# Row spectra of image 0 copied by two engines, inverse products over 32 partitions

## What was changed

ScalarE copies only two of the four row groups of each product `q` of image 0, and VectorE copies the other two, with a semaphore of its own; TensorE waits for both. For rows 0 to 127 VectorE does so before any bank, for rows 128 to 255 after its work on banks 2, 4, 6 and 8. The inverse products of both images read 32 partitions of the spectra and of `ew` instead of 128. The clearing of partitions 32 to 127 of `gs` and `oc` is gone, with its waits. VectorE's `prepare` comes after bank 11 instead of ahead of bank 0.

```diff
@@ gpsimd
-                nc.gpsimd.memset(gs[C:2 * C], 0.0).then_inc(gs_cleared, 1)
-                pl.wait_ge(gs_cleared, 1)
-                nc.gpsimd.memset(spectra_of(0, 1)[C:2 * C], 0.0).then_inc(gs_cleared, 1)
-                pl.wait_ge(gs_cleared, 2)
-                nc.gpsimd.memset(spectra_of(0, 1)[2 * C:P], 0.0).then_inc(gs_cleared, 1)
-                pl.wait_ge(gs_cleared, 3)
@@ tensor, row_spectra
                     if q >= 3:
                         pe.wait_ge(g_copied, n * 16 + half * 8 + q - 2)
+                        if n == 0:
+                            pe.wait_ge(g_copied_dve, half * 8 + q - 2)
@@ tensor, inverse_bank
                 if g % (NGI // 2) == 0:
                     pe.wait_ge(g_copied, n * 16 + 8 * (g // (NGI // 2)) + 8)
+                    if n == 0:
+                        pe.wait_ge(g_copied_dve, 8 * (g // (NGI // 2)) + 8)
...
-                    ins = nc.tensor.matmul(yps[:, g % 3, r], spectra_of(n, g // (NGI // 2))[:, row:row + S], ew[:], start=True, stop=True)
+                    ins = nc.tensor.matmul(yps[:, g % 3, r], spectra_of(n, g // (NGI // 2))[0:C, row:row + S], ew[0:C], start=True, stop=True)
@@ tensor
-                pe.wait_ge(gs_cleared, 1)
-                pe.wait_ge(gs_ready, 1)
                 for g in range(NGI):
-                    if g == NGI // 2:
-                        pe.wait_ge(gs_cleared, 3)
                     inverse_bank(0, g)
@@ scalar, copy_spectra
-                    for o in range(4):
+                    for o in range(2 if n == 0 else 4):
                         ins = nc.scalar.activation(spectra_of(n, half)[0:C, :, 4 * q + o], spectra_ps(n, half, q)[C * o:C * (o + 1)], ACT.Copy)
@@ vector
-            if second:
-                v.memset(gs[2 * C:P], 0.0).then_inc(gs_ready, 1)
+
+            def copy_spectra(half, q0):
+
+                for q in range(q0, q0 + 2):
+                    dve.wait_ge(g_ready, half * 8 + q + 1)
+                    for o in range(2, 4):
+                        ins = v.tensor_copy(spectra_of(0, half)[0:C, :, 4 * q + o], spectra_ps(0, half, q)[C * o:C * (o + 1)])
+                    ins.then_inc(g_copied_dve, 1)
@@ vector, input_banks
+                    if second and n == 0 and g in (2, 4, 6, 8):
+                        copy_spectra(1, g - 2)
@@ vector
-            early = 0 if second else NG
+            early = 3 * NG if second else NG
+            if second:
+                for q in range(0, 8, 2):
+                    copy_spectra(0, q)
             input_banks(0, 0, 0, early)
             prepare(c)
             input_banks(0, 0, early, NGI)
```

More of the change, by code:

```diff
@@ L136, in conv_phase @@
         turned = sem("turned")
-        gs_cleared = sem("gs_cleared")
-        gs_ready = sem("gs_ready")
         xa_loaded = [xa0_loaded, [sem(f"xa_loaded1_{j}") for j in range(NCH)]]
@@ L159, in conv_phase @@
         g_copied = sem("g_copied")
+        g_copied_dve = sem("g_copied_dve")
         y_ready = sem("y_ready")
```

## What the kernel has to compute

```python
x = x + _L0_conv_ref(_gn(x), L0_conv_weight)                  # 3x3 convolution, binary weights
x = x + _L1_conv_ref(_gn(x), L1_conv_weights1, L1_conv_weights2)   # spectral, 16 x 16 modes
x = x + _L2_conv_ref(_gn(x), L2_conv_w1, L2_conv_b1, L2_conv_w2, L2_conv_b2)   # depthwise 3x3, predicted taps
x = x + _L3_conv_ref(_gn(x), L3_conv_W2, L3_conv_b2, L3_conv_W1, L3_conv_b1)   # row LSTM
...
def _L1_conv_ref(x, weights1, weights2):
    x_ft = jnp.fft.rfft2(x)
    corner = jnp.einsum('bixy,ioxy->boxy', x_ft[:, :, :m1, :m2], w1c)
    out_ft = out_ft.at[:, :, :m1, :m2].set(corner)
    return jnp.fft.irfft2(out_ft, s=(h, w))
```

## Where the time went without the edit

| what | value |
|---|---|
| median of 3 runs | 1362.2 us (1360.94 to 1418.85) |
| profiled execution, its own time | 1358.18 us |
| its span, slowest core (cores: 1343.5 to 1356.4) | 1356.4 us |
| mean granted TensorE clock of that core | 0.947 |
| busy: TensorE, VectorE, ScalarE, GpSimd | 83%, 53%, 40%, 33% |
| TensorE busy 5.6 of 14 us, second phase's opening | 340 to 354 us |
| convolution of image 0 under way | from about 410 us |

### One profiled run, no edit

One profiled execution on the slowest core, in us unless ns is written; L12 is line 12 of the kernel. 1 busy time (PEld: TensorE's weight loads), 2 busy tenths in 40 slices (PEclk: granted clock), 3 DMA queues, 4 the chain that ended last, 5 costly groups with the idle time before them and its releaser, 6 DMA issues.

```text
span 1356.4 us, 17987 instructions; the slowest of 8 cores (1343.5 to 1356.4 us)
## 1 busy us (share of the span) xinstructions
PE 1127.2 (83%) x6068; PEld 688.5 (51%) x6068; DVE 714.6 (53%) x2554; ACT 536.0 (40%) x1672; POOL 441.8 (33%) x412
## 2 busy tenths in 40 slices
PE   0199999463679999996999888789999999999992
PEld 0033333133453444332665555578887777766661
DVE  4345322265472655222444444567677777777772
ACT  0022222141725241221333333356666666665661
POOL 0111120000451101120273855445455444444432
PEclk9999999677788999998899999999999999998996
DMA  9999799597975444783799330030400402203004
GB/s 187 210 273 269 161 305 322 128 270 144 214 153 127 113 125 117 183 201 94 118 198 195 50 51 12 5 58 1 63 1 2 63 1 32 32 1 60 4 1 62
DMA packets 267212, 156.16 MB, mean 115 GB/s; under 512 B 158928, under 2 KB 258832, under 8 KB 267088
## 3 DMA queue, kind: packets, MB, share of 16 engines
q1 hardware_dynamic: 210096, 85.66, 33.0%
q10 hardware_dynamic: 46656, 35.27, 10.1%
q0 software_dynamic: 10368, 34.09, 9.5%
HBM read 70.30 MB, written 50.33 MB: 89 GB/s over the span
## 4 chain that ended last, share of the span: by engine, by line
PE 32%; DVE 9%; ACT 7%; issue 2%; POOL 0%; DMA 0%; SPq 0%; DVEq 0%; POOLq 0%
PE sums_ls L1237 15%; PE sums_ls L1193 9%; PE vals_ls L1158 8%; DVE hid_ls L1372 4%; ACT vals_ls L1285 4%; DVE vals_ls L1352 2%; DVE ig_ls L1357 2%; ACT vals_ls L1293 2%; DVE cell_ls L1362 2%; ACT hid_ls L1298 1%; ACT gate_ls L1289 1%; POOL chunk_ls L1432 0%; DMA st_ls<-stats 0%; DVE wx L1344 0%; DVE hid_ls L1375 0%
## 5 line engine op out<-in xcount | busy, mean ns | idle before, releaser
L360 PE MATMUL cps_l<-xb_l,wf_l 128*64 128x512 f32 x744 | 335.3, 605 | 0.0
L1237 PEld LDWEIGHTS sums_ls<-hid_ls,wh 128*128 128x128 f32 x1632 | 220.0, 193 | 173.8 <-DVE hid_ls L1372 67.9
L1237 PE MATMUL sums_ls<-hid_ls,wh 128*128 128x76 f32 (+28 forms) x1632 | 267.6, 287 | 45.5 <-DVE hid_ls L1372 24.9
L1158 PE MATMUL vals_ls<-ones_ls,wh 128*128 128x288 f32 (+11 forms) x816 | 257.1, 419 | 6.7 <-POOL ones_ls L1416 6.7
L1432 POOL TENSOR_SCALAR chunk_ls<-hid_ls 64x512 f32<-64x512 f32 (+15 forms) x98 | 135.9, 1386 | 341.1 <-DVE hid_ls L1372 172.0
L1193 PE MATMUL sums_ls<-img_ls,wx 128*128 128x104 f32 (+32 forms) x1036 | 229.3, 337 | 4.8 <-ACT vals_ls L1285 4.8
L508 ACT ACTIVATE oc_l<-cps_l,nb_l 128x512 f32<-128x512 f32 x128 | 87.7, 687 | 304.5 <-PE cps_l L360 240.4
L1285 ACT ACTIVATE vals_ls<-sums_ls,bias 128x76 f32<-128x76 f32 (+28 forms) x408 | 124.2, 304 | 201.7 <-PE sums_ls L1237 199.4
L1372 DVE SCALAR_TENSOR_TENSOR hid_ls<-gate_ls,vals_ls 64x93 f32<-64x93 f32 (+28 forms) x664 | 153.2, 231 | 81.3 <-ACT vals_ls L1293 77.8
L358 PE MATMUL cps_l<-xa,wf_l 128*64 128x512 f32 x384 | 179.5, 617 | 9.7 <-issue 9.3
L685 DVE BATCH_NORM_STATS2 ost_l<-oc_l 128x6 f32<-128x512 f32 x128 | 82.2, 684 | 176.8 <-ACT oc_l L508 176.2
(11 more groups left out here) (160 smaller groups left out, 902.5 us busy)
## 6 DMA issues: line engine op xcount, KB each, us to landing
x<-oc_l ACTq DMA_DIRECT2D x252, 128.0 KB, 2.9
xb_l<-xa POOLq DMA_DIRECT2D x64, 258.0 KB, 4.1
xb_l<-xa_l POOLq DMA_DIRECT2D x64, 258.0 KB, 4.0
out_dram<-chunk_ls SPq DMA_DIRECT2D x30, 512.0 KB, 9.5
img_ls<-x SPq DMA_DIRECT2D x16, 896.0 KB, 18.7
xa<-in_x_dram SPq DMA_DIRECT2D x32, 256.0 KB, 12.1
xa_l<-in_x_dram SPq DMA_DIRECT2D x32, 256.0 KB, 12.9
xa<-x SPq DMA_DIRECT2D x8, 1024.0 KB, 28.9
```

What stands on the lines that cost most here:

```text
L360: ins = nc.tensor.matmul(cps[2 * C:P, b], wf[u][:, dw], copy_b[:, :, dw:dw + W], **f)
L1158: nc.tensor.matmul(spare[:, 0:n], tile(wh, 1), ones[:].rearrange("p r w -> p (r w)")[:, 0:n], start=True, stop=True)
L1237: nc.tensor.matmul(to[k], tile(wh, k), hid[:, (t - 1) % RING, r0:r1], start=False, stop=True, skip_group_check=True).then_inc(sums_ready[k ...
```

## Expected

Bounds: ScalarE's 32 copies (12.5 us), then partly VectorE. First sum at 349.6 us plus 36.7 of VectorE work gives 386, plus 4 of gaps 390, 6 us before 396.1; hence 1355 us, range 1349 to 1361.

## Timing with the edit

The edit cost 1.4% of the run time.

The changed kernel takes 1378.95 us (median of 5 runs, 1376.11 to 1412.7) against 1360.94 us for the kernel before in the same comparison (5 runs). The ratio is 1.0139, 95% interval 1.0118 to 1.0159: about 18 us slower, within the 2% class but well clear of noise, where 1355 us had been forecast. The 1412.7 us is an execution in which the cores of one die showed a lower granted clock; the ratio leaves such executions out on both sides.

The account below looks back on a forecast made before the run.

Parts of the forecast that it names:

- The step that failed: Inverse products narrowed to 32 partitions: neither their columns nor their number change, so given no effect on the time.
- The gain of 6 us: Second half of image 0: aggregation of its statistics at 390 us instead of 396.1, nearly all reaching the kernel's end.
- The earlier start: Inverse products of the second half: sixteen ScalarE copies at 0.39 us leave the opening, so products start 6.3 us earlier.
- the row of 0.31 us: Profile row for 128 elements, taken as a bound for VectorE's sixteen second-half copies, put at about 0.25 us each.
- the late preparation: VectorE's preparation of the taps, formerly under the copies, falls after bank 11 and adds some 4 us to VectorE's work.
- The last step of the sum: From the aggregation to the kernel's end: the 6 us gained there reach the end almost whole, giving 1355 us.
- The named danger: VectorE's copies cost 0.5 us each through PSUM contention, delaying sums and TensorE, clock low longer: 6 us lost plus 3, 1365 us.

## Looking back

### Why the prediction was wrong

**The main cause.** The inverse products now contract over 32 partitions instead of 128, and with that TensorE's clock stays at half for the whole stretch in which they stand alone. In the changed kernel 64 of them ran for 27.51 us without a pause at a granted clock of 0.50 (1.2 GHz); before, the same 64 ran at 1.00 (2.4 GHz) in 14.43 us. The stretch from the phase's first product to the aggregation of image 0's statistics grew from about 55.3 to 75.2 us. With 128 partitions put back in the changed kernel the ratio to the kernel before was 1.0005 (0.9982 to 1.0028); with only the partitions narrowed in the kernel before it was 1.0137 (1.0105 to 1.0169), against 1.0139 for the whole change.

**The step that failed.** The prediction said of the narrowing that it "changes neither their columns nor their number; I give it nothing". Columns and number are indeed the same, and at full clock so is the duration: a median of 374 ns over 32 partitions where they lie between convolution products, 379 ns over 128 partitions before. What changed was the clock. The 96 partitions that were cleared and multiplied held zeros, in the spectra and in `ew`, and added nothing to the sums, yet multiplying them kept the clock up.

The Trainium skill (TensorE: Matmul & The Clock Gate, "Why this matters for your kernels") says that a single matmul over 32 partitions takes the same time as one over 128. By that rule the narrowing is free, and the trace agrees only where both run at the same clock (374 against 379 ns). The Trainium skill (TensorE: Matmul & The Clock Gate, "What's actually happening") also says that the clock gate goes by how busy TensorE has been recently. This case's trace shows that being busy is not enough: 100% busy by the profile for 27.51 us, and still 0.50.

**The gain of 6 us.** The prediction let the products start 6.3 us earlier and carried 6 us of it to the aggregation. The earlier start was right: two engines copy in 6.5 us what one copied in 12.5, and the products started 7.8 instead of 13.5 us after the phase's first product, 5.7 us sooner against the 6.3 forecast. VectorE's copies, however, cost 0.40 us each (6.46 us for 16), not 0.25; the row of 0.31 us that was taken for a bound was none. What came behind the start failed on its own, apart from the clock: with 128 partitions in the changed kernel it was no faster than before. The prediction charged the late preparation 4 us of VectorE's time and did not follow TensorE into it. Moved alone to its place after bank 11, the preparation lengthened the stretch from 55.3 to about 61.8 us and the kernel by a ratio of 1.0053 (1.0027 to 1.0078): TensorE has three banks to fill, stands for 5.3 us, and begins again at 0.50. These 6.5 us are about the size of the head start: 55.3 - 5.7 + 6.5 = 56.1 us, against 56.4 and 56.6 measured with 128 partitions on the two cores that reached full clock. The clearing that this kernel needs made TensorE stand for another 1.4 to 2.5 us there; how much of the time that is, no run separates.

Left in front, the preparation would have held back the first sum too. The prediction had it lie under ScalarE's copies; in truth only a wait of 6.96 us for its constants lay there, and the work itself ran from 353.96 to 357.44 us, behind the copies, which ended at 353.97. The copies and the constants were two limits of nearly the same length, and the prediction saw one:

```profile
353.96 0.19 DVE L653 COPY w2r_l<-w2raw_l 128x32 f32<-128x32 f32 x1 [6.96 <-DMA b2c_l<-in_L_conv_b_dram]
```

With the copies shared, 128 partitions and the preparation first, the ratio was 0.9996 (0.9984 to 1.0007), and the constants landed 13.3 to 15.0 us after the phase began, while the products were ready at 7.8. That run carried a burden of its own: VectorE's preparation stood until GpSimd had cleared the last partitions, and the first sum came at 19.4 to 19.9 us. An estimate from its rows puts it at 16.8 to 18.5 us without that, no sooner than before, and leaves the shared copies some 2 us in what follows. That was not run.

The last step of the sum was off by 1 us besides: 6 us less than the 1362.2 us then measured for the kernel before is 1356, not 1355.

**The named danger.** The way to a slower time was given as contention in VectorE's copies that would keep the clock low through TensorE's waits. The copies are dearer than forecast, but they do not set the time: with the copies shared, 128 partitions and the preparation first, the kernel is as fast as before (0.9996). The low clock came with TensorE fully busy, not with its waits.

**What stays open.** The runs show that products over 32 and over 64 partitions, standing alone, keep the clock low and products over 128 do not; they do not show why. Both operands of the product were narrowed together, so the runs do not tell whether the stationary or the moving side matters. Nor was a count between 64 and 128 tried.

### What to carry to other kernels

A matmul whose contraction is padded with zeros is not wasteful by that alone: before narrowing it, look at the granted clock of the stretch, and at what else TensorE runs there. Narrow products among wide ones showed no cost here; alone, they nearly doubled their time (14.43 to 27.51 us for 64). What a repair needs is part of its price: the clearing for 128 partitions lay free beside long copies, and held up two engines once the copies were short. When work is moved out from under a wait, ask what else that wait was hiding, and when it is put between products, count the banks that TensorE can fill before it has to stand, and the half clock at which it returns.

### What the runs showed of the hardware

- Products over 64 partitions held the clock at 0.50 just as those over 32 did (75.1 to 75.2 us from the phase's first product to the aggregation in both). I had guessed that 64 would release it.
- With the preparation moved behind bank 11 alone, the clock fell while TensorE stood for 5.3 us (from 1.00 in 372 to 380 us to 0.50 in 385 to 388 us), and was back at 1.00 in 390 to 396 us under products over 128 partitions.
- VectorE's small copies from SBUF to SBUF stood while GpSimd cleared 64 partitions of SBUF (3.51 us): on all eight cores three of them took 2.3 to 3.8 us instead of 0.38 and ended 0.04 to 0.09 us after the clearing.
- In the run with 128 partitions and the late preparation a third level appeared. The stretches of its slowest core:

```profile
355.00:372.00 17.00, 14.45 (x62) 11.93 (x61) 15.27 (x32) 9.12 (x21) 10.33 (x7) 0.81 1.10 206
...
378.00:382.00 4.00, 4.00 (x10) 3.19 (x11) 2.57 (x5) 0.60 (x1) 1.23 (x1) 0.50 1.11 209
382.00:400.50 18.50, 15.73 (x60) 12.96 (x58) 15.67 (x25) 4.79 (x8) 10.21 (x9) 0.81 0.70 132
```

At 0.81 the stretch from the phase's first product to the aggregation took 58.7 us on this core, 2.1 us more than the 56.6 us on core 0, which went between 0.50 and 1.00 there without stopping at 0.81. The Trainium skill (TensorE: Matmul & The Clock Gate, "Seeing it yourself") tells of a peak-current limit at 13/16 of the clock, for the whole die, under dense products on three or more of its cores. 13/16 is 0.81, so the level agrees. That it takes the whole die does not: cores 2 and 3 showed 0.81 in this run while cores 0 and 1 of the same die did not, and with 128 partitions for image 0 only, cores 4 and 5 showed it and cores 6 and 7 did not. It bears on the spread between cores, not on the result: on the cores whose mean clock was 0.941 or more, spans averaged 1349.9 us with 128 partitions and 1350.4 us in the kernel before.
